# Ten more chunks' output products in 16-bit parts, in a fused two-layer kernel on eight cores

**Profile.** The page is one execution under the profiler, slowest core; times in us unless marked ns, Lnnn a source line. Parts: engine busy times, 40 slices in busy tenths (PEclk is TensorE's granted clock), DMA queues, the critical chain, the costliest instruction groups (busy, mean ns, idle before and its releaser), DMA issues.

```text
span 128.4 us, 3272 instructions; the slowest of 8 cores (127.6 to 128.4 us)
## 1 busy us (share of the span) xinstructions
PE 120.7 (94%) x1044; PEld 98.3 (77%) x1044; DVE 100.3 (78%) x350; ACT 83.3 (65%) x210; POOL 72.1 (56%) x93
## 2 busy tenths in 40 slices
PE   6988899999599999998998999999999999999992
PEld 2265678888478678764766899999999999999991
DVE  1569999989998865288883999889698867877573
ACT  3026588997696889975569646566644587767740
POOL 8503869998900375937865024954623188865740
PEclk9999999999999999999999999999999999999999
DMA  3755599500017059600000000200000010000001
GB/s 110 165 127 211 132 326 343 220 10 3 5 9 235 2 154 242 224 3 0 5 0 0 0 0 3 42 0 0 0 5 0 0 46 0 3 0 5 3 0 41
DMA packets 5074, 8.57 MB, mean 67 GB/s; under 512 B 671, under 2 KB 2848, under 8 KB 5058
## 3 DMA queue, kind: packets, MB, share of 16 engines
q1 hardware_dynamic: 4834, 8.16, 21.7%
q0 software_dynamic: 80, 0.14, 0.7%
q10 hardware_dynamic: 144, 0.07, 0.2%
HBM read 8.25 MB, written 0.26 MB: 66 GB/s over the span
## 4 chain that ended last, share of the span: by engine, by line
PE 71%; DMA 9%; DVE 8%; ACT 3%; SPq 3%; issue 3%; POOL 1%; DVEq 0%
PE bank L2139 14%; PE bank L304 8%; PE bank L306 8%; PE bank L305 8%; DMA bo<-in_rows 6%; PE bank L1960 4%; PE bank L1803 4%; PE bank L1814 4%; DMA a_wa<-in_wa 3%; PE bank L1828 2%; PE bank L1943 2%; PE bank L1987 1%; PE bank L1856 1%; PE bank L2110 1%; DVE f_xn L130 1%
## 5 line engine op out<-in xcount | busy, mean ns | idle before, releaser
L930 ACT ACTIVATE si<-bank 128x256 f32<-128x256 f32 x48 | 18.5, 385 | 14.5 <-PE bank L306 13.5
L1428 DVE TENSOR_TENSOR gated<-bank,si 128x256 f32<-128x256 f32 x48 | 20.0, 419 | 4.9 <-ACT si L930 4.5
L661 POOL TENSOR_TENSOR agl<-gated,agh 128x256 f16<-128x256 f32 x22 | 14.6, 671 | 10.3 <-ACT agh L940 5.2
L629 POOL TENSOR_TENSOR a_p<-a_p 77x512 f16<-77x512 f32 x13 | 14.9, 1155 | 2.3 <-ACT a_p L797 1.8
L2139 PE MATMUL bank<-l_w,gated 128*128 128x128 f32 x104 | 15.8, 276 | 0.0
L2139 PEld LDWEIGHTS bank<-l_w,gated 128*128 128x128 f32 x104 | 13.6, 192 | 0.3
L304 PE MATMUL bank<-xh,w2l 128*128 128x256 f16 x48 | 13.1, 273 | 0.1
L306 PE MATMUL bank<-xh,w2h 128*128 128x256 f16 x48 | 13.1, 273 | 0.0
L306 PE MATMUL bank<-xh,w1h 128*128 128x256 f16 x48 | 13.1, 273 | 0.0
L304 PE MATMUL bank<-xh,w1l 128*128 128x256 f16 x48 | 13.1, 273 | 0.0
L305 PE MATMUL bank<-xl,w2h 128*128 128x256 f16 x48 | 13.1, 273 | 0.0
(11 more groups left out here) (239 smaller groups left out, 342.1 us busy)
## 6 DMA issues: line engine op xcount, KB each, us to landing
ring<-in_w SPq DMA_DIRECT2D x8, 384.0 KB, 8.4
l_w<-in_w SPq DMA_DIRECT2D x4, 384.0 KB, 7.1
wf<-in_wf SPq DMA_DIRECT2D x1, 526.5 KB, 4.1
ring<-in_ws SPq DMA_DIRECT2D x2, 256.0 KB, 8.0
we<-in_ws SPq DMA_DIRECT2D x1, 512.0 KB, 9.3
a_wa<-in_wa SPq DMA_DIRECT2D x3, 128.0 KB, 4.1
wl<-in_wl SPq DMA_DIRECT2D x1, 265.0 KB, 4.4
x<-in_x SPq DMA_DIRECT2D x1, 256.0 KB, 2.8
```

The lines of the kernel that those rows point to most:

```text
L629: nc.gpsimd.tensor_tensor(p2[:, u % 4, :], p32[:, u % 2, :], p1[:, u % 4, :], ALU.subtract)\
L661: nc.gpsimd.tensor_tensor(agl[:, n % HALVES, :], ag[:, n % SLOTS, :], agh[:, n % HALVES, :], ALU.subtract).then_inc(ag_low.sem, 1)
L930: nc.scalar.activation(si[:, n % 2, :], bank_h1[n % 2][:, 0:GT], ACT.Silu).then_inc(si_ready.sem, 1)
L1428: nc.vector.tensor_tensor(out, bank_h2[n % 2][:, 0:GT], si[:, n % 2, :], ALU.mult)\
```

**Timings so far.**

| | us |
|---|---|
| median of three executions | 131.04 |
| the profiled execution | 130.21 |
| its span on the slowest core (all cores 127.6 to 128.4) | 128.4 |
| TensorE busy (matmuls) | 120.7 |
| VectorE busy | 100.3 |
| ScalarE busy | 83.3 |
| GpSimd busy | 72.1 |
| granted clock of TensorE | full on all cores |

**Computes.**

```python
def _swiglu(u, w1, w2, w3):
    h = jnp.einsum('...d,hd->...h', u, w1)
    v = jnp.einsum('...d,hd->...h', u, w2)
    return jnp.einsum('...h,dh->...d', jax.nn.sigmoid(h) * h * v, w3)
gate = jnp.einsum('bsd,ed->bse', x, Wg) + routing_bias
_, top_idx = jax.lax.top_k(gate, K)                    # K = 4 of E = 8, D = 128, H = 341
mask = jax.nn.one_hot(top_idx, E, dtype=gate.dtype).sum(-2)
masked_gate = jnp.where(mask > 0, gate, -jnp.inf)
weights = jax.nn.softmax(masked_gate, axis=-1) * mask
out = _swiglu(x, Ws1, Ws2, Ws3)
h1 = jnp.einsum('bsd,ehd->ebsh', x, W1)
h2 = jnp.einsum('bsd,ehd->ebsh', x, W2)
eo = jnp.einsum('ebsh,edh->ebsd', jax.nn.sigmoid(h1) * h1 * h2, W3)
out = out + jnp.einsum('ebsd,bse->bsd', eo, weights)
# the whole: x += tanh(g) * L0_xattn(ln(x)); x += tanh(g) * L0_ffn(ln(x));
#            x += tanh(g) * L1_xattn(ln(x)); x += tanh(g) * L1_ffn(ln(x))
```

**Change tried.**

`SPLIT` now begins at step 14, so that the last ten chunks of the first group have their output products in 16-bit parts as well. The twelve pieces of the third weights are split in the order in which the steps from 14 need them (`W3_SEQUENCE`), and sooner; the waits of GpSimd's `w3_low_` and `product_low` for the second group's norm and router are gone. The sequences of ScalarE, VectorE, GpSimd and TensorE are ordered anew over the whole kernel, the first attention included: for instance the second group's first mixture (`front_turn(1)`, `front_encode(1)`, the router of `first_logits(1)`) begins earlier, and more `up` steps stand between a chunk's products and its `down`. Three waits of TensorE are added or raised (`keep_warm`, `out_turn`, `fold_bias`).

```diff
--- before.py
+++ after.py
@@ -315,11 +315,9 @@
 SLOTS = 5
 HALVES = 4
 W3_STEPS = CH // 2
-W3_LOOPS = (11, 11, 12, 13, 14, 15, 16, 17, 18, 19, 20, 21)
-W3_FIRST = 3
-W3_COMPARED, W3_RANKED = 6, 9
-W3_LATE = (5, 8)
-SPLIT = range(CH, G * CH - 2)
+SPLIT_FROM = 14
+SPLIT = range(SPLIT_FROM, G * CH - 2)
+W3_SEQUENCE = tuple(dict.fromkeys(c * W3_STEPS // CH for c in ORDER[SPLIT_FROM:]))
 
 
 def build(nc, x_d, ctxt_d, gates_d, wa_d, rows_d, const_d, ws_d, wf_d, wl_d, sel0_d, sel1_d, w1_d, w2_d, w3_d, out_d):
@@ -541,17 +539,18 @@
 
         def due(n, lags):
 
-            return [m for m in range(G * CH) if m + lags[m // CH] == n]
+            return [m for m in range(G * CH) if m + lags[m >= (SPLIT_FROM if lags is DOWN_LAG else CH)] == n]
 
         def wait_slot(engine, n):
 
             if n - SLOTS in SPLIT:
-                engine.wait_ge(ag_low.sem, n - SLOTS - CH + 1)
+                engine.wait_ge(ag_low.sem, n - SLOTS - SPLIT_FROM + 1)
             elif n >= SLOTS:
                 engine.wait_ge(down_made.sem, n - SLOTS + 1)
 
         def w3_part(tile, i):
-            return tile[:, i * W1C // W3_STEPS:(i + 1) * W1C // W3_STEPS]
+            at = W3_SEQUENCE[i]
+            return tile[:, at * W1C // W3_STEPS:(at + 1) * W1C // W3_STEPS]
 
         def xh_of(g):
             return x[:, g * NB:(g + 1) * NB, :]
@@ -645,19 +644,11 @@
 
                 def w3_low_(i):
                     pool.wait_ge(w3_high.sem, i + 1)
-                    if i == W3_FIRST:
-                        pool.wait_ge(b_norm.rows.sem, b_norm.rows.upto(1))
-                    if i == W3_COMPARED:
-                        pool.wait_ge(router1.steps.sem, router1.steps.upto(1, 2))
-                    if i == W3_RANKED:
-                        pool.wait_ge(router1.ranks.sem, router1.ranks.upto(1))
                     nc.gpsimd.tensor_tensor(w3_part(w3l, i), w3_part(w3, i), w3_part(w3h, i), ALU.subtract)\
                         .then_inc(w3_low.sem, 1)
 
                 def product_low(n):
-                    pool.wait_ge(ag_high.sem, n - CH + 1)
-                    if n == SPLIT[0]:
-                        pool.wait_ge(router1.steps.sem, router1.steps.upto(1))
+                    pool.wait_ge(ag_high.sem, n - SPLIT_FROM + 1)
                     nc.gpsimd.tensor_tensor(agl[:, n % HALVES, :], ag[:, n % SLOTS, :], agh[:, n % HALVES, :],
                                             ALU.subtract).then_inc(ag_low.sem, 1)
 
@@ -736,49 +727,47 @@
                 nc.gpsimd.dma_start(sel0[0:2 * E0, :], sel0_d).then_inc(sel0_in.sem, 16)
 
                 values_third()
-                for n in range(0, 9):
+                second_part(0)
+                output_bias(0)
+                for n in range(1, 11):
                     second_part(n)
-                output_bias(0)
-                for n in range(9, 12):
-                    second_part(n)
+                output_bias(1)
+                second_part(11)
+                second_part(12)
                 f_inverse(0)
-                second_part(12)
-                output_bias(1)
-                for n in range(2, 5):
-                    piece_low_(n)
+                clear_selectors()
+                piece_low_(2)
+                piece_low_(3)
                 f_inverse(1)
                 ffn_bias(0)
-                piece_low_(5)
-                piece_low_(6)
+                ffn_bias(1)
+                for n in range(4, 7):
+                    piece_low_(n)
                 d_inverse(0)
                 a_inverse(0)
-                clear_selectors()
                 attention_bias(0)
                 piece_low_(7)
                 b_inverse(0)
                 piece_low_(8)
-                ffn_bias(1)
+                load_selectors()
                 d_inverse(1)
+                piece_low_(9)
                 a_inverse(1)
-                load_selectors()
-                piece_low_(9)
                 attention_bias(1)
                 piece_low_(10)
-                for n in range(0, 3):
+                for n in range(0, 5):
                     w3_low_(n)
+                product_low(14)
+                w3_low_(5)
                 b_inverse(1)
-                for n in range(3, 9):
-                    w3_low_(n)
-                product_low(24)
-                product_low(25)
-                w3_low_(9)
-                for n in range(26, 30):
+                for n in range(15, 19):
+                    product_low(n)
+                    w3_low_(n - 9)
+                for n in range(19, 30):
                     product_low(n)
                 w3_low_(10)
-                for n in range(30, 33):
-                    product_low(n)
                 w3_low_(11)
-                for n in range(33, 46):
+                for n in range(30, 46):
                     product_low(n)
 
 
...
-                    silu(n + 11)
+                silu(13)
+                silu(14)
+                product_high(14)
+                for n in range(15, 19):
+                    silu(n)
+                product_high(15)
+                silu(19)
+                product_high(16)
                 b_full(1)
                 b_high(1)
-                w3_high_(7)
-                silu(18)
-                silu(19)
-                w3_high_(8)
-                silu(20)
-                silu(21)
                 w3_high_(9)
-                silu(22)
+                for n in range(20, 25):
+                    silu(n)
+                    product_high(n - 3)
                 second_exp(1)
-                for n in range(23, 26):
+                silu(25)
+                for n in range(22, 25):
+                    product_high(n)
+                for n in range(26, 28):
                     silu(n)
-                product_high(24)
-                silu(26)
-                product_high(25)
-                scale_gates(1)
-                silu(27)
-                product_high(26)
-                b_keep(1)
+                    product_high(n - 1)
+                w3_high_(10)
+                w3_high_(11)
                 silu(28)
                 product_high(27)
                 silu(29)
-                w3_high_(10)
-                w3_high_(11)
-                for n in range(28, 46):
+                silu(30)
+                product_high(28)
+                product_high(29)
+                silu(31)
+                b_keep(1)
+                scale_gates(1)
+                for n in range(32, 35):
+                    silu(n)
+                product_high(30)
+                silu(35)
+                for n in range(31, 35):
                     product_high(n)
-                    silu(n + 2)
+                for n in range(36, 47):
+                    silu(n)
+                    product_high(n - 1)
+                silu(47)
 
                 act.wait_ge(x_out.sem, x_out.upto(1))
...
-                second_part(13)
                 output_divide(2)
                 piece_low_by_vector(0)
+                second_part(15)
                 piece_low_by_vector(1)
-                second_part(14)
-                second_part(15)
-                shared_gate(8, 1.0)
-                shared_gate(17, 0.0)
                 residual0(2)
                 output_sum(3)
+                front_stat(1, 0)
                 first_logits(0)
+                output_inverse(3)
                 first_equal(0)
                 first_greater(0)
                 first_top(0)
                 first_step(0, 0)
                 first_shift(0)
                 first_step(0, 1)
-                output_inverse(3)
-                first_step(0, 2)
                 output_divide(3)
-                for n in range(3, 8):
+                for n in range(2, 9):
                     first_step(0, n)
                 front_input_low(0)
-                first_step(0, 8)
                 residual0(3)
-                front_stat(1, 0)
                 front_stat(1, 1)
                 front_moment(1, 0)
                 front_moment(1, 1)
-                for n in range(0, 8):
+                for n in range(0, 4):
                     gated0(n)
                 front_row(1, 0)
                 front_row(1, 1)
+                gated0(4)
+                shared_gate(8, 1.0)
+                shared_gate(17, 0.0)
+                for n in range(5, 8):
+                    gated0(n)
                 tail_low(0)
+                front_input_low(1)
+                first_logits(1)
+                first_equal(1)
+                first_greater(1)
+                first_top(1)
+                first_step(1, 0)
                 tail_stat(0, 0)
                 tail_stat(0, 1)
                 tail_moment(0, 0)
                 tail_moment(0, 1)
+                first_shift(1)
...
                 second_equal(1)
+                gated1(22)
+                second_shift(1)
+                product(24)
                 second_greater(1)
-                second_shift(1)
-                for n in range(18, 20):
```

(273 more changed lines are left out.)

195 lines of the change are left out of this document (94 added, 101 removed).

**Forecast.** The prediction took TensorE to set the time from 75 us to the end. From 131.04 us it subtracted 1.1 for ten output products and 0.2 for the new order ahead of 75 us: 129.7 us, within 128.2 to 131.5.

**After the run.** The kernel now needs 3.1% less time.

The kernel after takes 126.96 us (126.56 to 127.09, four executions) against 131.08 us (129.97 to 131.6) before: ratio 0.9692, 95% interval 0.9626 to 0.9757, so 4.1 us or 3.1% faster. On another chip the same kernel gave 0.9654 (0.9602 to 0.9706). The prediction had 129.7 us, range 128.2 to 131.5.

A forecast was written before the change was run, and what follows sets the result against it.

The forecast's parts named there:

- The size of the reordering: New order ahead of 75 us, which no rows could sum: 0.2 us gained, an estimate.
- The term of the ten products: Ten chunks' output products, four float32 matmuls (0.45 us) to six 16-bit (0.34 us): 1.1 us off the path.
- TensorE is the bound from 75 us on: From 75 us to the end TensorE sets the time, busy all 5.00 us of the stretches at 95 and 105.
- The casts and subtractions: Ten added casts on ScalarE (4.0 us) and ten subtractions on GpSimd (6.7 us) hide in idle time.
- The earlier split of the third weights: Twelve splits, 669 ns each, up to 10 us sooner beside GpSimd's other work: fits, but the tight part.
- The wait of 0.25 us at each of the ten chunks: Longer gate product, cast, subtraction chain; with front losing 1 us, +3.5 - 1.1, 133.4 us; slower by over 2%: 0.05.

**Why the prediction was wrong.**

**The size of the reordering was the step that failed.** The prediction summed 1.1 us for ten output products that go from four float32 matmuls (0.45 us) to six 16-bit ones (0.34 us), and put the new order of everything ahead of 75 us at 0.2 us, because no row priced it. With the new orders only ahead of the second mixture, and everything behind as before, the kernel took 128.03 us where the kernel before took 131.73 on the same chip: 3.7 us, ratio 0.9721, where the whole change gave 4.1 us and 0.9692 on its chip. That is the main cause of the outcome. With the old orders in front and the new ones and all ten products behind, it took 130.68.

**These 3.7 us are two things.** 2.7 us are a shorter span of the cores that run at full clock (the median over them, called the undisturbed span here: 128.1 to 125.4). The other 1.0 us is the granted clock of TensorE. In the kernel before, TensorE is busy only 0.93 us of the two from 33 to 35 us. In 29 of its 32 executions one to three of the eight cores had a mean granted clock of 0.987, and such a core ends near 129.4 us instead of 128. Traces that caught this, of two kernels with the same front order in this part, show the granted clock fall from 2.4 to 1.2 GHz right behind the hole, for 3.4 us. The time is that of the slowest core. Two useless matmuls of 0.22 us put into the hole left the undisturbed span at 127.9 us, ended all falls of the clock and took 1.0 us off the time (ratio 0.9922, 0.9898 to 0.9946); since nothing else on TensorE moved, this shows the hole to be the cause of the falls. TensorE is then busy about 3.1 us of the four from 32 to 36, in the kernel before 2.67. On another chip, with GpSimd made to wait for the norm rows of this part, the falls ended as well and the time went from 131.73 to 130.22 us, 1.5 us less, with the undisturbed span 0.1 us shorter. So the falls cost 1.0 to 1.5 us. In the new order TensorE is busy 1.95 of the two microseconds from 33 to 35, and no core fell in eight executions. The Trainium skill, "TensorE: Matmul & The Clock Gate", Part 1, states that the gate that follows TensorE's activity has these two levels and none between; the traces agree, with 1.00 and 0.50 and mixed values only in windows that hold a change.

**This could have been suspected before.** The three times of before were 129.97, 131.04 and 131.6 us, the profiled execution 130.21 with a span of 128.4: the median lay 0.8 us above an execution whose cores all ran at full clock. The prediction subtracted its terms from 131.04 as if every execution were like the profiled one, and the one profile could not show the falls. What pointed to them is the pair of windows at 33 and 34 us in which TensorE, nearly full in the stretches around, is busy 0.63 and 0.30 us of one.

**Where the 2.7 us come from is settled in part.** The largest single cause found is a collision. In the kernel before, VectorE's two norm rows for the first mixture (the subtraction and scaling ahead of TensorE's turn of them) took 1.65 us instead of 0.60 while a GpSimd subtraction of 1.15 us and a bias addition of 0.71 ran. The Trainium skill, "SBUF — State Buffer", in "SBUF: two separate sides", describes a port pair that GpSimd and, in some forms of instruction, VectorE share, and that one of them holds for a whole instruction; the traces agree, with up to 0.97 us for a row beside such a neighbour and 0.34 without. The new order finishes GpSimd's subtraction first. With only that subtraction and the root before it exchanged back in the new kernel, the collision cost 0.8 us up to the first mixture's gates, the undisturbed span grew from 124.6 to 125.25 and the time from 126.75 to 127.77 us. In the old order the collision was taken away by another means, GpSimd made to wait until the rows were written, and that was worth only 0.1 us of span: its late subtraction stretched VectorE's next instruction to 1.20 us and held TensorE's next product for 0.25. Whether the exchange would have paid in the old order was not tried, so these two runs do not tell the kind of remedy from the order around it. The load of the Silu table ahead of the last relu, with two casts of the third weights behind, was worth 0.4 us of span in the old kernel, and no time outside its interval (0.9953 to 1.0017). The remaining 1.4 to 1.7 us are not tied to single moves; that they come from the order of the front as a whole is shown, which moves they are is open.

**The term of the ten products was right in kind and somewhat large.** The prediction took 1.1 us for them. Without them the new kernel took 127.87 us, its undisturbed span 1.0 us longer and its last output product 0.6 us later; by the ratios to the kernel before, taken on different chips, the products are worth 0.2 to 0.7 us. On TensorE the saving itself is there: from the first output product to the last, by the distances from one matmul's start to the next, 4.4 us less of float32 and 3.4 us more of 16-bit output products. But part of it comes back. The second group's last norm rows take 1.06 us in the kernel after, beside one of the new GpSimd subtractions, and VectorE's next results come some 0.45 us later for it. TensorE's spread of gates near 90 us waits for one of them: it starts 0.28 us behind the matmul ahead of it, where 0.11 is usual. Timeline of the kernel after, VectorE, GpSimd and TensorE:

```profile
88.73 1.06 DVE L130 TENSOR_SCALAR l_b_xn<-x,b_norm_mv,b_norm_root 128x128 f32<-128x128 f32 x2
...
89.04 0.67 POOL L652 TENSOR_TENSOR agl<-gated,agh 128x256 f16<-128x256 f32 x1 [1.14 <-ACT agh L929]
...
90.23 0.27 PE L306 MATMUL bank<-xh,w1h 128*128 128x256 f16 x1
90.51 0.28 PE L2117 MATMUL bank<-gt,l_sel 128*128 128x256 f16 x1
```

The same rows in the kernel after without the ten products:

```profile
89.32 0.59 DVE L130 TENSOR_SCALAR l_b_xn<-x,b_norm_mv,b_norm_root 128x128 f32<-128x128 f32 x2
```

The change had taken away the wait that kept GpSimd off these rows. The 0.17 us of TensorE behind them, and another 0.10 us ahead of a matmul near 102 us, are in the trace of every core in two executions of the kernel after, and of no core without the ten products. The rest of what lies between 1.1 us and the smaller measured gain is not traced to a wait, and the kernel after with that wait put back was not run.

**What held.** TensorE is the bound from 75 us on, before and after: up to 120 us it is busy 4.99 to 5.00 us of every 5. The casts and subtractions hid in ScalarE's and GpSimd's idle time, at the predicted 0.40 and 0.67 us. The earlier split of the third weights fitted. The wait of 0.25 us at each of the ten chunks, which the prediction named as the way to a slower kernel, did not come. From the start of one matmul to the start of the next, what TensorE's timeline has beyond the usual distance adds up to 0.5 us in the 51 from the first output product to the last, and to 0.25 us without the ten products.

**What to carry to other kernels.**

A reordering has to be priced where TensorE isn't full, not only where it is: go through windows of one microsecond ahead of the dense part and list each hole with what ended it, for each is a gain that an order may take (taking one alone can merely move the wait, as with GpSimd held back here). Where the median lies above the profiled execution, look at the granted clock of every core in every execution, and at what TensorE did just before it fell; a few idle matmuls in that hole may give back a microsecond at once. When VectorE's instruction is two or three times its usual length, look at what GpSimd ran at that moment, and test the remedy inside the order in which it will stand: holding GpSimd back in the old order was worth 0.1 us of span, letting its subtraction run first in the new one 0.65.

**What was not expected of the hardware.**

The granted clock fell behind a hole that was never one long wait: TensorE's idle pieces around 33 to 35 us were 0.39, 0.64 and 0.29 us, with matmuls between. It fell on about a fifth of the cores and not on the same ones: 56 of 256 core executions of the kernel before, with the same program and nearly the same times. Why one core fell and its neighbour did not is open. With about 3.1 us of matmuls in the four from 32 to 36, instead of 2.67, it never fell in 48 core executions; with 3.35 (GpSimd made to wait for the norm rows in the old order) and 3.53 (the collision put back in the new order) never in 32 each.
